# Sixteen stores of split expert weights, each given a wait on the expert loop's progress

## The chip, the cores and the metric

One Trainium2 chip, one of its cores. The time is the device time of one execution in microseconds (us). The kernel before took 1319.13 us, the median of three runs (1318.91 to 1320.59). The profiled execution took 1318.82 us.

## The reference, cut to what matters

A block of three parts on 2048 tokens of width 512: a mixture of experts, a state-space mixer with 8 groups, and the same mixture of experts again, with the same weights.

```python
def _L0_ffn_ref(x, gate_w, expert_w, expert_b):      # T = 2048, D = 512, E = 8 experts, top 2
    logits = jnp.einsum('td,ed->te', xf, gate_w)
    top_w, top_i = jax.lax.top_k(logits, TOPK)
    top_w = jax.nn.softmax(top_w.astype(jnp.float32), axis=-1).astype(x.dtype)
    gates = zeros((T, E)).at[arange(T)[:, None], top_i].set(top_w)
    y = jnp.einsum('td,edo->eto', xf, expert_w) + expert_b[:, None, :]
    return jnp.einsum('te,eto->to', gates, y)

x = L0_attn_hidden_states
x = x + 0.5 * _L0_ffn_ref(_layernorm(x), gate_w, expert_w, expert_b)
x = x + _L0_attn_ref(_layernorm(x), ...)             # projection, conv, scan over time, gating, projection
x = x + 0.5 * _L0_ffn_ref(_layernorm(x), gate_w, expert_w, expert_b)
```

## The kernel before, in words

**Precision.** A float32 matrix is split into two parts, HI (rounded to the matmul's format) and LO (the rest), and a product is the sum of three: HI by HI, HI by LO, LO by HI. In the first mixture the eight expert matrices are loaded once (`load_expert`, 1 MB each). ScalarE makes the HI parts (`w_hi`) and VectorE the LO parts (`w_low`, L597), both in SBUF: sixteen pieces of 1 MB. The second mixture does not split them again: the sixteen pieces are stored to DRAM in `keep_experts` (L432, tensors w_parts_hi and w_parts_lo) and brought back by `fetch_expert` (L426, from GpSimd's queue). What waits for those stores is one line in `last_pool`, far behind, at the end of the mixer: `pool.wait_ge(w_kept, 32 * NE)`.

**Expert loop.** The tokens are sorted by expert into 39 slot tiles of 128 rows (`SLOT_LOOPS` = 13 turns of `U` = 3). Below they are counted from 0 to 38. Each goes through five engines' queues, with three buffers of each kind in turn:

- GpSimd gathers its rows from xn_rows in DRAM with an indirect DMA (L615, "the gather", 256 KB). It is issued once TensorE has transposed the tile three before it, which frees the buffer.
- TensorE transposes it (L519, 4 matmuls, "the turn"). ScalarE and VectorE make its HI part (L592) and LO part (L748) out of PSUM.
- TensorE multiplies it by its expert's matrix (L530, 12 matmuls, "the product"), which counts up `product_done`. TensorE's order is: the turn of tile n+1, then the product of tile n. Ahead of a product it reads the number of the expert out of SBUF into a register (`value_load`).
- VectorE adds the bias and writes mix_y_sb (L757). It first waits for the store of the tile three before, `m.y_out[u]`.
- GpSimd scatters the result to pair_rows in DRAM with an indirect DMA (L609, "the scatter", 256 KB), behind the gather of the tile five later.

TensorE, ScalarE and VectorE run the loop as a hardware loop. GpSimd's part is written out. At the start of the loop TensorE adds `U` to `product_done`, so the count reads 3 + n when n tiles have been multiplied.

**SP's queue.** SyncE (SP) issues the ordinary DMAs, in the order in which they stand: the loads of the expert matrices and stores of the normalised rows, the bias (L458), then `keep_experts`, then `pick_up` (L444 and the lines ahead of it), which waits for all scatters of the first mixture and after which `read_back` reads pair_rows for the combination with the gates (L779). The mixer's first weight loads follow on the same queue. The program's order on SP is written by hand and nothing reorders it.

Of the kernel before, what the change touches and what calls it, by code (L numbers as in the profile page):

```python
# [43 lines left out]
U = 3  # L44
# [68 lines left out]
def build(nc, hidden, w_in, b_in, conv_w, conv_b, a_log, d_param, dt_bias, norm_w, w_out, b_out,  # L113
          mup, gate_w, expert_w, expert_b, out):
    ctx = ExitStack()
    with ctx:
# [311 lines left out]
        def keep_experts(sp, m):  # L428
            sp.wait_ge(m.w_lo_made, NE)
            for e in range(NE):  # L430
                for p in range(2):
                    sp.dma_start(w_parts[p][e * P:(e + 1) * P, :], m.w[p][:, e * KD * D:(e + 1) * KD * D].bitcast(F32)).then_inc(w_kept, 16)  # L432

        def pick_up(sp, m):
# [11 lines left out]
        def mix_sync(sp, m):  # L446
            nm = m.norm

            for q in range(NQ):
                for e in {0: (0, 1), 1: (2,), 2: (3, 4)}.get(q, ()):  # L450
                    load_expert(sp, m, e)
                sp.wait_ge(nm.xn_ready, nm.at(NT, (q + 1) * QT))
                sp.dma_start(xn_rows[q * BLK:(q + 1) * BLK, :].rearrange("(t p) d -> p t d", p=P), m.xn[:, q % 2, :, :]
                             ).then_inc(nm.stored[q % 2], 16)
            for e in range(5, NE):
                load_expert(sp, m, e)
            sp.wait_ge(params_T, 1)
            sp.dma_start(m.eb[:], expert_b.rearrange("e d -> (e d)").partition_broadcast(P)).then_inc(bias_in, 16)  # L458
            keep_experts(sp, m)
            pick_up(sp, m)  # L460
# [329 lines left out]
        m = mixes[0]  # L790
# [1419 lines left out]
```

## Time and profile before

| | us |
|---|---|
| median of three runs | 1319.13 |
| profiled execution, whole time | 1318.82 |
| its span on the core | 1316.8 |
| TensorE busy (matmul) | 1116.3 |
| VectorE busy | 984.3 |
| ScalarE busy | 568.4 |
| GpSimd busy | 304.1 |

The span is the time from the first to the last instruction on the core; 2.0 us of the execution lie around it. All instants are counted from the span's start. "Landing" of a DMA is the time from its issue until its semaphore shows that all bytes are there. A chain of waits is followed back from the last instruction: each piece is what released the next, so a piece that becomes shorter moves all behind it, unless something else is then late.

### The profile page before, as it was taken

How to read it: one execution, taken by the hardware profiler on the slowest of the kernel's cores; microseconds unless marked ns; L12 is line 12 of the kernel's file. 1: busy time of each engine (PE TensorE's matmuls, PEld its weight loads, DVE VectorE, ACT ScalarE, POOL GpSimd, SP SyncE). 2: the span in 40 equal slices, each digit the busy share in tenths (PEclk: the TensorE clock that was granted, in tenths of full speed). 3: DMA queues.
4: the chain of work that ended last, by engine and by line, in shares of the span. 5: the costliest groups of instructions: out<-in, count | busy, mean ns of one | idle time of the engine just before them, and what ended most of it. 6: DMA issues, size and time to landing. Idle time of an engine off the chain costs nothing.

```text
span 1316.8 us, 26372 instructions
## 1 busy us (share of the span) xinstructions
PE 1116.3 (85%) x7747; PEld 886.2 (67%) x7748; DVE 984.3 (75%) x1596; ACT 568.4 (43%) x1285; POOL 304.1 (23%) x280
## 2 busy tenths in 40 slices
PE   4368995395879999999999999999999997499980
PEld 2246784384657778778777777787777784378860
DVE  5843332977678999998999999989989997534436
ACT  5511110458645454555546464645455455111110
POOL 1034553120001111111111111121111122266640
PEclk9779998697889999999999999999999998699995
DMA  9679545566683434333442423243334325885439
GB/s 357 230 299 413 168 163 165 204 115 159 206 213 91 113 95 117 106 92 95 120 106 74 125 88 114 84 117 106 99 96 120 82 82 198 311 332 165 159 122 380
DMA packets 113935, 213.33 MB, mean 162 GB/s; under 512 B 13759, under 2 KB 41003, under 8 KB 109511
## 3 DMA queue, kind: packets, MB, share of 16 engines
q1 hardware_dynamic: 96688, 150.59, 36.8%
q0 software_dynamic: 16896, 61.88, 14.4%
q14 instruction: 52, 0.42, 0.1%
q8 instruction: 21, 0.34, 0.1%
q10 hardware_dynamic: 278, 0.10, 0.0%
HBM read 149.60 MB, written 62.91 MB: 161 GB/s over the span
## 4 chain that ended last, share of the span: by engine, by line
PE 53%; DVE 27%; issue 10%; ACT 5%; DMA 3%; DVEq 1%; POOL 1%; SPq 0%; ACTq 0%; POOLq 0%
PE bank L530 16%; PE bank L1172 10%; PE bank L1078 10%; DVE x_c L1376 7%; PE bank L1041 3%; DVE xres L779 3%; PE bank L1105 3%; DVE wts L1398 3%; PE bank L519 2%; DVE x_c L1459 2%; DVE xres L1450 2%; PE bank L1090 2%; PE bank L1135 1%; DVE w_lo L1358 1%; DMA pair_rows<-mix_y_sb,mix_place 1%
## 5 line engine op out<-in xcount | busy, mean ns | idle before, releaser
L1078 PE MATMUL bank<-xn_hi,w_hi 128*128 128x512 f32 x512 | 207.8, 406 | 4.7 <-DVE w_lo L1358 4.7
L1078 PE MATMUL bank<-xn_lo,w_hi 128*128 128x512 f32 x512 | 201.1, 393 | 0.0
L1078 PE MATMUL bank<-xn_hi,w_lo 128*128 128x512 f32 x512 | 201.1, 393 | 0.0
L757 DVE TENSOR_TENSOR mix_y_sb<-bank,mix_eb 128x512 f32<-128x512 f32 x78 | 54.0, 692 | 171.8 <-issue 95.5
L1172 PE MATMUL bank<-wo_hi,y_both 128*128 128x512 f32 x512 | 169.0, 401 | 2.5 <-DVE y_both L1372 1.4
L1398 DVE TENSOR_TENSOR_SCAN wts<-a_flat,ident 128x512 f32<-128x512 f32 x128 | 163.2, 1276 | 4.0 <-DMA a_flat<-a_rows 4.0
L592 ACT CAST mix_xg_T_hi<-bank 128x512 fp32r<-128x512 f32 x78 | 45.8, 587 | 256.7 <-PE bank L519 256.7
L1376 DVE SCALAR_TENSOR_TENSOR x_c<-x_raw,par,x_c 128x512 f32<-128x512 f32 x192 | 143.2, 760 | 10.7 <-DVE x_c L1376 0.9
L1514 POOL TENSOR_TENSOR rs_grp<-v_grp,minus_half 128x4 f32<-128x4 f32 x32 | 58.6, 1831 | 358.8 <-DVE v_grp L1427 358.8
L1508 POOL TENSOR_TENSOR c_ring<-c_ring,e_ring 128x512 f32<-128x512 f32 x32 | 56.8, 1775 | 340.4 <-DMA e_ring<-e_rows 181.7
L1078 PEld LDWEIGHTS bank<-xn_hi,w_hi 128*128 128x128 f32 x512 | 97.0, 189 | 30.1 <-DVE w_lo L1358 5.1
L1172 PEld LDWEIGHTS bank<-wo_hi,y_both 128*128 128x128 f32 x512 | 97.9, 191 | 23.6 <-DVE y_both L1372 1.8
L615 POOL DMA_INDIRECT mix_xg<-xn_rows,mix_table x78 | 78.3, 1004 | 143.1 <-PE bank L519 73.3
L1300 ACT ACTIVATE x_tok<-bank,dt_tok 128x64 f32<-128x64 f32 x512 | 108.7, 366 | 5.6 <-issue 2.1
L1078 PEld LDWEIGHTS bank<-xn_hi,w_lo 128*128 128x128 f32 x512 | 97.0, 189 | 20.7
L1078 PEld LDWEIGHTS bank<-xn_lo,w_hi 128*128 128x128 f32 x512 | 97.1, 190 | 18.6
L530 PE MATMUL bank<-mix_w_all,mix_xg_T_hi 128*128 x312 | 102.6, 411 | 2.8 <-DVE mix_y_sb L757 1.9
L1172 PE MATMUL bank<-wo_lo,y_both 128*128 128x512 f32 x256 | 101.1, 395 | 0.0
L609 POOL DMA_INDIRECT pair_rows<-mix_y_sb,mix_place x78 | 77.1, 989 | 59.7 <-DVE mix_y_sb L757 52.4
L1450 DVE SCALAR_TENSOR_TENSOR xres<-bank,rs_grp,xres 128x512 f32<-128x512 f32 x128 | 89.5, 739 | 0.8 <-PE bank L1172 0.5
L1421 DVE TENSOR_TENSOR wts<-wts,g_in 128x1024 f32<-128x1024 f32 x64 | 78.2, 1223 | 5.3 <-DVE b_dec L1410 0.2
L530 PE MATMUL bank<-mix_w_hi,mix_xg_T_hi 128*128 x156 | 66.1, 423 | 8.4 <-issue 8.3
(265 smaller groups left out, 2119.7 us busy)
## 6 DMA issues: line engine op xcount, KB each, us to landing
a_flat<-a_rows SPq DMA_DIRECT2D x128, 256.0 KB, 3.7
w_raw<-in_L_attn_W_in_dram SPq DMA_DIRECT2D x36, 256.0 KB, 3.9
mix_w_raw<-in_L_ffn_expert_w_dram SPq DMA_DIRECT2D x8, 1024.0 KB, 11.7
xn_rows<-mix_xn SPq DMA_DIRECT2D x8, 1024.0 KB, 7.6
w_parts_hi<-mix_w_hi SPq DMA_DIRECT2D x8, 1024.0 KB, 20.6
w_parts_lo<-mix_w_lo SPq DMA_DIRECT2D x8, 1024.0 KB, 22.9
mix_w_raw<-pair_rows SPq DMA_DIRECT2D x8, 1024.0 KB, 10.3
g_rows<-g_stage SPq DMA_DIRECT2D x16, 512.0 KB, 3.2
```

What stands on the lines that cost most here:

```text
L530: last = nc.tensor.matmul(out_banks[u][:], m.xg_T[px][:, u, k, :], m.weights(pw, e, k), start=(k == 0 and n == 0), stop=(k == KD - 1 and n ...
L609: nc.gpsimd.indirect_dma_start(pair_rows[:, :], bass.IndirectOffsetOnAxis(m.place[:, n:n + 1], 0), m.y_sb[:, n % U, :], None).then_inc(m.y ...
L615: nc.gpsimd.indirect_dma_start(m.xg[:, n % U, :], None, xn_rows[:, :], bass.IndirectOffsetOnAxis(m.table[:, n:n + 1], 0)).then_inc(m.xg_in ...
L1078: last = nc.tensor.matmul(banks[i % 2][:], w_grp[pw][:, i, k, :], xn[px][:, k, b.tb * BLK:(b.tb + 1) * BLK], start=(k == 0 and n == 0), st ...
L1172: last = nc.tensor.matmul(out_bank(b, i)[:], y_part[py][:, j, i * P:(i + 1) * P], wo[pw][:, j, :], start=(j == 0 and n == 0), stop=(j == C ...
L1300: last = nc.scalar.activation(x_tok[:, c, h * HD:(h + 1) * HD], half_banks[c // 2][:, first:first + HD], ACT.Copy, scale=dt_tok[:, ds(b.gr ...
L1376: ins = nc.vector.scalar_tensor_tensor(dst, src[:, k:k + BLK], w[k], dst, ALU.mult, ALU.add)
L1398: nc.vector.tensor_tensor_scan(wts[:, c, :], a_rep[:, c, :], ident4[:], 0.0, ALU.mult, ALU.add).then_inc(scan_done, 1)
L1421: nc.vector.tensor_tensor(w, w, g, ALU.mult).then_inc(wts_ready, 1)
L1450: nc.vector.scalar_tensor_tensor(row, out_bank(b, i)[:], rs_grp[:, b.par, i:i + 1], row, ALU.mult, ALU.add).then_inc(out_added, 1)
L1508: nc.gpsimd.tensor_tensor(c_ring[:, b.par, :], c_ring[:, b.par, :], e_ring[:, b.par, :], ALU.mult).then_inc(cdec_made, 1)
L1514: nc.gpsimd.tensor_tensor(rs_grp[:, b.par, :], v_grp[:], minus_half[:, 0:QT], ALU.pow).then_inc(rs_ready, 1)
```

## The change

Ahead of each of the sixteen stores SP now waits for `product_done` to reach 3 + 2k, where k = 2e + p is the store's number from 0 to 15. Store k is therefore issued when 2k tiles have been multiplied; the first only has the wait that it had before.

```diff
         def keep_experts(sp, m):
             sp.wait_ge(m.w_lo_made, NE)
             for e in range(NE):
                 for p in range(2):
+                    sp.wait_ge(m.product_done, U + 2 * (2 * e + p))
                     sp.dma_start(w_parts[p][e * P:(e + 1) * P, :], m.w[p][:, e * KD * D:(e + 1) * KD * D].bitcast(F32)).then_inc(w_kept, 16)
```

No instruction changes its place in any queue. SP's rows around the stores, before: the bias, the first stores, and the reading back that stands behind the last (w_parts are the stores, mix_w_raw the buffer read into).

```order
L458 DMA mix_eb<-in_L_ffn_expert_b_dram 128x4096 [waits params_T]
L432 DMA w_parts_hi<-mix_w_hi 128x2048 [waits mix_w_lo_made]
L432 DMA w_parts_lo<-mix_w_lo 128x2048
L444 DMA mix_w_raw<-pair_rows 128x4x512 [waits y_out2,y_out1,y_out0]
L444 DMA mix_w_raw<-pair_rows 128x4x512
```

The two kinds of store alternate, eight of each; here each kind is shown once. The same place after the change:

```order
L459 DMA mix_eb<-in_L_ffn_expert_b_dram 128x4096 [waits params_T]
L433 DMA w_parts_hi<-mix_w_hi 128x2048 [waits mix_product_done,mix_w_lo_made]
L433 DMA w_parts_lo<-mix_w_lo 128x2048 [waits mix_product_done]
L445 DMA mix_w_raw<-pair_rows 128x4x512 [waits y_out2,y_out1,y_out0]
L445 DMA mix_w_raw<-pair_rows 128x4x512
```

What moved is only the moment of issue of fifteen of the sixteen stores. Behind the last of them stands the wait for the scatters, as before.

## Rows read from the trace of the kernel before

**Rows 1.** The page, 40 slices: busy tenths of TensorE and the DMA engines.
```profile
PE   4368995395879999999999999999999997499980
DMA  9679545566683434333442423243334325885439
```
**Rows 2.** Chain of waits through the first expert loop: start us, us, what.
```profile
83.36 2.78 PE bank L530 x12
...
102.19 0.44 PE bank L519 x4
102.62 0.65 issue
103.27 3.07 PE bank L530 x12
...
139.39 2.78 PE bank L530 x12
...
207.28 2.79 PE bank L530 x12
...
210.51 5.61 PE bank L530 x24
...
221.06 8.21 DMA mix_w_raw<-pair_rows
```
**Rows 3.** Stretches: length, busy of PE, PEld, DVE, ACT, POOL, clock, DMA share, GB/s.
```profile
83.36:135.92 52.56, 44.97 (x210) 34.55 (x208) 16.76 (x26) 7.63 (x13) 25.43 (x26) 1.00 0.98 397
142.39:206.80 64.41, 64.41 (x321) 52.77 (x319) 25.78 (x40) 11.73 (x20) 38.17 (x39) 1.00 0.48 159
```
**Rows 4.** Landing of the last store, number 15, issued at 95.56 us.
```profile
DMA to landing us min/median/max: 38.0/38.0/38.0
```
**Rows 5.** Landing of the 12 gathers issued from 83.36 to 132 us.
```profile
DMA to landing us min/median/max: 8.9/10.3/10.8
```
**Rows 6.** Landing of the 13 gathers issued from 159 to 200 us.
```profile
DMA to landing us min/median/max: 3.3/3.3/4.1
```
**Rows 7.** Landing of the seven scatters issued from 100 to 130 us.
```profile
DMA to landing us min/median/max: 8.5/10.2/10.6
```
**Rows 8.** Landing of the 18 scatters issued from 144 to 200 us.
```profile
DMA to landing us min/median/max: 2.7/2.9/3.5
```
**Rows 9.** GpSimd in order of time, a gather and a scatter: start us, us.
```profile
94.75 0.97 POOL L615 DMA_INDIRECT mix_xg<-xn_rows,mix_table  x1 [0.74 <-PE bank L519]
...
122.14 0.99 POOL L609 DMA_INDIRECT pair_rows<-mix_y_sb,mix_place  x1 [1.84 <-DVE mix_y_sb L757]
```
**Rows 10.** VectorE in order of time, two results three tiles apart.
```profile
121.17 0.69 DVE L757 TENSOR_TENSOR mix_y_sb<-bank,mix_eb 128x512 f32<-128x512 f32 x1 [3.23 <-issue]
...
133.71 0.69 DVE L757 TENSOR_TENSOR mix_y_sb<-bank,mix_eb 128x512 f32<-128x512 f32 x1 [2.74 <-DMA pair_rows<-mix_y_sb,mix_place]
```
**Rows 11.** Landing of the gather issued at 94.75 us.
```profile
DMA to landing us min/median/max: 10.0/10.0/10.0
```
**Rows 12.** TensorE in order of time: two turns, and a product's first matmul.
```profile
93.88 0.60 PE L519 MATMUL bank<-ident,mix_xg 128*128 128x128 f32 x4
...
106.17 0.60 PE L519 MATMUL bank<-ident,mix_xg 128*128 128x128 f32 x4
107.23 0.49 PE L530 MATMUL bank<-mix_w_hi,mix_xg_T_hi 128*128 x1 [0.46 <-issue]
```
**Rows 13.** Landing of the first store, issued at 75.53 us.
```profile
DMA to landing us min/median/max: 3.9/3.9/3.9
```
**Rows 14.** Landing of the second store, issued at 75.91 us.
```profile
DMA to landing us min/median/max: 6.1/6.1/6.1
```
**Rows 15.** Ten microseconds of the second expert loop, columns as in rows 3.
```profile
1150.00:1160.00 10.00, 10.00 (x50) 8.17 (x50) 3.49 (x6) 1.76 (x3) 5.57 (x7) 0.97 1.05 381
```
**Rows 16.** Landing of the gathers from 1120 to 1180 us.
```profile
DMA to landing us min/median/max: 3.3/5.6/9.1
```
**Rows 17.** Chain of waits in the second expert loop.
```profile
1160.96 7.35 DMA pair_rows<-mix_y_sb,mix_place
...
1170.36 4.60 PE bank L530 x12
```

## The prediction

> **What bounds the kernel now.** I read the page first. TensorE is nearly always busy in the long middle, the mixer, which has no store of this kind. In the digits of the DMA engines [rows 1] the first slices are high, and slices 3 to 5 (66 to 165 us) hold the first expert loop, where TensorE's digits rise to 6, 8 and 9. The question is what happens there, so the next view is the chain of waits. From 77 to 216 us it is TensorE all the way, with the turn and the product in alternation [rows 2]. The chain shows two paces. From the product of tile 15 at 139.39 to that of tile 36 at 207.28 there are 21 tiles in 67.89 us, 3.233 us each: a product of 2.80 us or a little less, a turn of 0.44 us, no gap. From the product of tile 1 at 83.36 to that of tile 15 at 139.39 there are 14 tiles in 56.03 us, and the first 13 of them, up to 135.92, take 52.56 us, 4.04 us each. In a tile of that stretch the turn at 102.19 is followed by 0.65 us with nothing on TensorE, and the product takes 3.07 us [rows 2]. So the loop's first third is slower at the same work.
>
> The table of stretches says why it is not the clock: the granted clock is 1.00, the upper of the two levels (2.4 GHz), in both [rows 3]. What differs is the DMA: share 0.98 at 397 GB/s in the slow stretch, 0.48 at 159 GB/s in the fast one. All sixteen stores are issued between 75.5 and 95.6 us and the last lands 38.0 us after its issue, at 133.6 us [rows 4]. TensorE finds its pace again at the next tiles. In the same time a gather lands after 10.3 us (median), afterwards after 3.3 us [rows 5, 6], and a scatter after 10.2 us, afterwards 2.9 us [rows 7, 8].
>
> How a late landing reaches TensorE can be followed on two loops, each three tiles long because there are three buffers.
>
> The scatter's loop: a result of VectorE starts at 121.17 us, its scatter is issued at 122.14, it takes up to 10.6 us to land, and the result three tiles later, which reuses the buffer, starts at 133.71; the row names the scatter as what ended its wait [rows 7, 9, 10]. VectorE's order puts the LO part of the next tile but one right behind that result, and TensorE needs it for its product. With the median landing the loop is 0.97 + 10.2 + 0.97 = 12.1 us, over 3 tiles 4.05 us. That is the slow pace.
>
> The gather's loop: the turn at 93.88 frees the buffer, the gather is issued at 94.75 and lands 10.0 us later, and the turn that needs it starts at 106.17, 1.4 us after the landing, with a gap of 0.46 us behind it [rows 9, 11, 12]. This is 12.3 us, 4.1 us a tile. The two are so close that I can't say which is the last; both consist mostly of a landing. The loop is bound by its small DMAs in this stretch, and by TensorE in the other.
>
> **The change, part by part.** It adds fifteen waits that last, and moves the issue of fifteen stores of 1 MB. It moves nothing else.
>
> *What goes.* If no gather is late, the tiles from 83.36 to 139.39 us run at the fast pace. These are 14 tiles in 56.03 us; at 3.233 us they take 45.26 us. Gain: 10.8 us. Tile 0, ahead of these, stays as it is.
>
> *What each store costs in its new place.* Store k starts when 2k tiles are done, so one is issued in every 2 x 3.233 = 6.47 us. The cost of one on the DMA engines comes from the two stretches [rows 3]. Gather and scatter move 0.524 MB a tile, in the slow stretch 13 x 0.524 / 52.56 us = 130 GB/s; at the fast stretch's rate of 0.48 share for 159 GB/s this takes a share of 0.39. The stores have the other 267 GB/s with a share of 0.59. One store of 1.05 MB is then 3.9 us at that rate, and 2.3 us of all engines if they did nothing else. The first store, with no other in front, lands in 3.9 us, the second, 0.4 us behind it, in 6.1 us [rows 13, 14]. So a new store is gone before the next one comes. The load in the loop is 0.48 + 2.3 / 6.47 = 0.84 of the engines, under 1.
>
> *Whether a landing is late.* At the fast pace both loops may take 3 x 3.233 = 9.70 us. Less what is not landing, the gather may land after 9.70 - 0.87 - 1.42 = 7.4 us and the scatter after 9.70 - 1.94 = 7.8 us. Without stores they take 3.3 and 2.9 us [rows 6, 8]. Bounds for a gather that meets one store: from below 3.3 us; with the whole store ahead of it 3.3 + 2.3 = 5.6 us; from above, if it creeps as in the burst for the 6.1 us that a store may be there and then goes at its usual rate, 6.1 + (1 - 6.1/10.3) x 3.3 = 7.4 us. The same for a scatter: 2.9, 5.2 and 7.3 us. All lie within what is allowed, the gather's last one just at the edge. I take 5.6 and 5.2 us, because they follow from the engines' time, and no late tile from them. For one late tile near the start, where the buffers fill, I leave 0.3 us, somewhat less than half of the 0.8 us that a tile of the slow stretch costs. On the other side the end is zero: a store in its new place gives no gain of its own.
>
> The nearest rows to this state are in the second loop, where 8 MB of fetches are issued between the gathers. From 1150 to 1160 us the DMA engines are full (1.05, 381 GB/s) and TensorE is still busy 10.00 of 10 us [rows 15], while gathers land after 5.6 us in the median, 9.1 at most [rows 16]. A full DMA for a short time does not reach TensorE; a long one does. It is also a warning. A scatter of 7.35 us on the chain ends with a product of 4.60 us from 1170.36 instead of one of some 2.8 us [rows 17].
>
> The Trainium skill (DMA: Bandwidth & Descriptors, Queues, rings and completion order) states that each DMA engine takes turns between the queues it has work for, a whole packet from one before it changes to the next. By this rule a gather is delayed by a store as strongly when one store is queued as when sixteen are, for as long as it is there. It would make the upper of the three bounds the right one, and the sum would lie between the forecast, with the 7.4 us just kept, and the second rival.
>
> *What the waits hold up.* Behind the stores on SP stands the wait for all scatters. Store 15 is issued when 30 tiles are done. At the fast pace that is 83.36 + 29 x 3.233 - 0.44 = 176.7 us, and it lands by 183 us at the latest (6.1 us). The last two products end at 210.51 + 5.61 = 216.12 us [rows 2], then at 205.3 us. Nothing behind on SP's queue is held up, and the fetches of the second mixture come 900 us later. The end of the loop stays as it is: the last result, its scatter, then reading back in 8.21 us from 221.06 [rows 2], all 10.5 us earlier. From there to the end every step follows the one before, with no transfer fixed by an earlier stage, so I expect the gain to come through whole.
>
> *Sum.* 10.8 - 0.3 = 10.5 us. Against its own execution: 1318.82 - 10.5 = 1308.3 us, the span 1306.3. The median of the runs is 0.3 us above that execution, so the forecast is 1308.6 us.
>
> **The rivals.**
>
> *1. Partly late.* The stores come at the end of a product, together with the gather, so their meetings are not random. If 15 tiles are each late by 0.24 to 0.4 us, from less than a third to half of the full 0.81 us (4.04 - 3.23), 3.6 to 6 us are lost: 1312.2 to 1314.6 us. For it: the upper bound of 7.4 us is the allowed 7.4 us. Against it: TensorE's full ten microseconds beside full DMA engines [rows 15].
>
> *2. The price is per MB, not per crowd.* The burst costs 10.8 us for 16 MB, 0.67 us per MB, whatever the crowd. If each store delays the tile that it meets by this, 15 stores cost 10.1 us and the gain is 0.7 us: 1318.4 us, no change. For it: in the burst a gather's data waited its turn behind stores, and one store might be enough. Against it: a store alone is gone in about 4 us, and the gather has 7.4 - 3.3 = 4.1 us of room.
>
> *3. Slower.* A spread store stays for the whole 6.5 us until the next, and the loop never gets out of the slow pace. It decides as soon as gathers land after more than 7.4 us throughout. Then 30 tiles instead of 14 take 4.04 us: 30 x 0.81 = 24.3 us, less the 10.8 us of before, is 13.5 us: 1332.6 us. For it: the stores now lie in 30 tiles instead of 14. Against it: the load of 0.84.
>
> *4. It doesn't do what it says,* the stores pile up all the same or stand in front of reading back. The counts speak against it: store 15 is 22 us ahead of the loop's end. This has no share of its own.
>
> **How the numbers follow.** The forecast has 0.77, with a range of its own from 1307.0 to 1310.8 us (nothing lost at all, or 2 us lost, and half a microsecond of spread). Rival 1 has 0.13, rival 2 0.06, rival 3 0.04. A change under 0.2% (2.6 us), about what a measurement of this kernel can tell from none, is "same". Faster: 0.77 + 0.13 = 0.90, less 0.01 for a loss beyond rival 1, so 0.89. Same: 0.07. Slower: 0.04. The range goes from 1306.8 to 1313.4 us, into the better half of rival 1, and leaves out the rest.
>
> **What the new profile would show.** The chain through the loop has products every 3.23 us from tile 1 on, no issue piece of 0.6 us behind a turn, and the last product ends near 205.6 us. The DMA share is near 0.84 from 83 to 180 us. Gathers land after 3.3 to 6 us. The stores' issues lie some 6.5 us apart up to 177 us, each landing within 4 to 6 us. From reading back on everything is 10.5 us earlier and of the same length. The forecast is wrong if gathers land after more than 7.4 us, if issue pieces remain in every second tile, or if the loop gains its 10.8 us and the mixer gives them back.

## The result and the profile after

The changed kernel takes 1315.03 us, the median of six runs (1312.29 to 1316.77), beside 1319.56 us for the kernel before (six runs). The ratio is 0.9961, with a 95% interval of 0.9947 to 0.9976. The change helps, by 4.5 us and not by the 10.5 us of the forecast, and 1315.03 us lies above the range given, which ended at 1313.4 us. Repeated in a later job (e8 below) the ratio was 0.9965 (0.9952 to 0.9979).

The page after, the lines that answer to [rows 1] (busy tenths in 40 slices):

```profile
span 1313.6 us, 26373 instructions
PE   4369994596879999999999999999999997489970
DMA  9658875475583323333433334233424235884439
```

The DMA's digits are spread over slices 4 to 6 now, 8, 8, 7 where 9, 5, 4 stood. TensorE's digit in slice 4 is 9 and was 8. The chain of waits through the first expert loop (start us, us, what) answers to [rows 2]:

```profile
99.46 2.80 PE bank L531 x12
102.26 0.44 PE bank L520 x4
102.70 0.27 issue
102.97 3.06 PE bank L531 x12
106.03 0.44 PE bank L520 x4
...
205.77 5.61 PE bank L531 x24
...
216.31 7.75 DMA mix_w_raw<-pair_rows
```

The last products end at 205.77 + 5.61 = 211.38 us, 4.7 us earlier than before and 6 us later than forecast. A pair of tiles, from 99.46 to 106.46, takes 7.00 us, not 6.47: the second has 0.27 us of idle time ahead of its product and 3.06 us in it instead of 2.80. The product itself is not slower. The next rows show the turn and the product of the tile before it, which was on time:

```profile
98.86 0.60 PE L520 MATMUL bank<-ident,mix_xg 128*128 128x128 f32 x4
99.22 0.48 PE L531 MATMUL bank<-mix_w_hi,mix_xg_T_hi 128*128 x1
```

A product on time starts at 99.22, 0.24 us before its turn has ended at 99.46, and the chain leaves this overlap out of it. A late one has no overlap. The idle 0.27 us and the longer 0.26 us together are how late the product is, 0.5 us. From the second product to the end the loop takes 211.38 - 82.58 = 128.80 us; before it was 132.76 us, and with no slow tile it would be 122.0 us. The loss is spread thinly over the whole time of the stores: fifteen tiles, every second one, start their product 0.2 to 0.6 us late.

Landings of gathers, of scatters and of the stores with LO parts, in this order, while the stores run (84 to 182 us), which answer to [rows 5], [rows 7] and [rows 11, 14]:

```profile
DMA to landing us min/median/max: 3.9/4.9/5.5
...
DMA to landing us min/median/max: 2.8/4.0/4.8
...
DMA to landing us min/median/max: 4.1/5.1/5.5
```

Everything that the forecast said of the DMA is there: gathers at most 5.5 us where 5.6 was taken and 7.4 allowed, scatters at most 4.8 us for 5.2, stores gone in 4.1 to 5.5 us, a share of 0.87 for 0.84 (row below). No landing is late: each turn follows the product ahead of it without a gap, and each scatter that VectorE has to wait for landed 3 us or more before the product that it also waits for had ended. And yet every second tile is slow.

What stands between two products that the prediction did not count are the reads of the expert's number into a register (`value_load`, one on TensorE ahead of each product, one on VectorE ahead of each result). The table of one line shows them as TENSOR_LOAD, with durations in ns, min/median/max, and first and last start. Kernel before, TensorE's reads during the burst, after it, and in the second loop beside the fetches; then VectorE's, during the burst and after it:

```profile
L525 PEldq TENSOR_LOAD <-mix_emap_i x12: 786/1127/1242, 86.3 to 131.1; - x12
...
L525 PEldq TENSOR_LOAD <-mix_emap_i x20: 297/302/316, 144.8 to 205.8; - x20
...
L525 PEldq TENSOR_LOAD <-mix_emap_i x6: 299/310/463, 1146.5 to 1163.9; - x6
...
L756 DVEq TENSOR_LOAD <-mix_emap_i x13: 393/981/1459, 83.0 to 132.9; - x13
...
L756 DVEq TENSOR_LOAD <-mix_emap_i x20: 302/377/568, 142.4 to 203.7; - x20
```

The changed kernel, TensorE's reads while the stores run, then the single read ahead of the product at 102.97, and VectorE's ahead of the result at 100.17:

```profile
L526 PEldq TENSOR_LOAD <-mix_emap_i x30: 297/446/937, 84.6 to 184.6; - x30
...
L526 PEldq TENSOR_LOAD <-mix_emap_i x1: 928/928/928, 101.6 to 101.6; - x1
...
L757 DVEq TENSOR_LOAD <-mix_emap_i x1: 592/592/592, 99.2 to 99.2; - x1
```

A read of 0.30 us takes 1.13 us (median) in the burst, and up to 0.94 us in the changed kernel. Beside the fetches of the second loop, with the DMA engines just as full, it takes 0.31 us.

In the changed kernel the path can be followed with VectorE's rows in order of time:

```profile
100.17 0.69 DVE L758 TENSOR_TENSOR mix_y_sb<-bank,mix_eb 128x512 f32<-128x512 f32 x1 [2.43 <-issue]
100.78 0.68 DVE L749 TENSOR_TENSOR mix_xg_T_lo<-bank,mix_xg_T_hi 128x512 fp32r<-128x512 f32 x1
```

A product ends at 99.03, and SP issues a store at 99.06. VectorE reads its number (99.2, 0.59 us), adds the bias (100.17), makes the LO part (100.78 to 101.46); TensorE reads its own number (101.6, 0.93 us) and starts the product at 102.97, 0.44 us after the read. This path spans two tiles. TensorE's own work between the two products is a turn, a product and a turn, 0.44 + 2.80 + 0.44 = 3.68 us. Less the overlap of 0.24 us, the later product could start 3.44 us after the end of the first. The path takes 3.94 us, so the product is 0.5 us late. With reads of 0.38 and 0.30 us the path would take 3.1 us and be hidden. The two slow reads add 0.84 us, of which about 0.3 us had room.

### The profile page after: what moved, and what is told of

Same layout as the page of the kernel before. It is cut to its first block, busy times and chain, and to the rows that moved or that the text cites. A ratio compares the mean times of both kernels' runs of the same rounds, so it can differ in the third digit from the quotient of the medians.

```text
span 1313.6 us, 26373 instructions
## 1 busy us (share of the span) xinstructions
PE 1117.6 (85%) x7747; PEld 886.2 (67%) x7748; DVE 983.8 (75%) x1596; ACT 568.3 (43%) x1285; POOL 304.4 (23%) x280
## 4 chain that ended last, share of the span: by engine, by line
PE 53%; DVE 27%; issue 10%; ACT 5%; DMA 3%; DVEq 1%; POOL 1%; SPq 0%; ACTq 0%; POOLq 0%
PE bank L531 16%; PE bank L1173 10%; PE bank L1079 10%; DVE x_c L1377 7%; PE bank L1042 3%; PE bank L1106 3%; DVE xres L780 3%; PE bank L520 2%; DVE x_c L1460 2%; DVE wts L1399 2%; DVE xres L1451 2%; PE bank L1091 2%; PE bank L1136 1%; DMA pair_rows<-mix_y_sb,mix_place 1%; DVE w_lo L1359 1%
## 5 line engine op out<-in xcount | busy, mean ns | idle before, releaser
L1377 DVE SCALAR_TENSOR_TENSOR x_c<-x_raw,par,x_c 128x512 f32<-128x512 f32 x192 | 143.2, 760 | 10.7 <-DVE x_c L1377 0.9
## 6 DMA issues: line engine op xcount, KB each, us to landing
mix_w_raw<-pair_rows SPq DMA_DIRECT2D x8, 1024.0 KB, 10.2
```

The costliest lines, as they stand in the source:

```text
L1377: ins = nc.vector.scalar_tensor_tensor(dst, src[:, k:k + BLK], w[k], dst, ALU.mult, ALU.add)
```

## The experiments

Three theories went into the first four runs. A: reading SBUF by a store slows the register reads, which lie on this path of two tiles. B: the landings of gather and scatter, as in the prediction. C: DMA traffic slows TensorE's instruction stream in general. All ratios are to the kernel before on the same chip in the same job, with 95% intervals.

**e1, TensorE's read earlier.** The read of tile n stands ahead of the turn of tile n+1.

`slot_expert` is the `value_load`, and `early` is true in the first mixture. The loop's lines are shown; the turn of three tiles behind the loop is changed in the same way.

```diff
+                    e = slot_expert(i, u) if early else None
                     turn_slots(i + (u + 1) // U, (u + 1) % U)
-                    expert(i, u)
+                    expert(i, u, e)
```

> The changed kernel, but in the first expert loop TensorE's sequencer reads the expert's number of tile n into its register ahead of the turn of tile n+1 instead of right ahead of the product of tile n. Theory A (register reads): a store that reads SBUF slows this read from 0.30 us to as much as 0.94 us, and the read stands on a path over two tiles (result, LO part, read, product) that has no room. Moved ahead, it is off this path. A expects: the issue pieces of 0.2 to 0.4 us and the products of 3.04 us in every second tile go, period 3.23 to 3.3 us from tile 1 on, the last product ends near 205 us instead of 211.4, the whole 5 to 6.5 us below the changed kernel's 1315.0, so 1308.5 to 1310 us. Theory B (late landings of gather and scatter): no change, 1315 us. Theory C (DMA traffic slows TensorE's instruction stream in general): no change, 1315 us.

Measured: ratio 0.9899 (0.988 to 0.9918), median 1307.15 us beside 1321.38 us. The loop from its second product to the last takes 203.84 - 81.78 = 122.06 us, with a period of 3.23 or 3.24 us but for one of some 3.3 us. The ratio stands for 13.3 us (10.8 to 15.8), where the loop became 10.7 us shorter; what the rest is, if it is more than noise, stays open. The chain:

```profile
101.18 2.80 PE bank L537 x12
103.98 0.44 PE bank L520 x4
```

The stretch of 84 to 180 us (length, busy of PE, PEld, DVE, ACT, POOL, clock, DMA share, GB/s):

```profile
84.00:180.00 96.00, 96.00 (x477) 78.74 (x476) 37.42 (x59) 17.60 (x30) 58.03 (x60) 1.00 0.91 323
```

TensorE's reads:

```profile
L526 PEldq TENSOR_LOAD <-mix_emap_i x15: 322/587/1439, 85.3 to 130.9; - x15
```

The same stretch of the changed kernel:

```profile
84.00:180.00 96.00, 93.13 (x446) 73.84 (x446) 35.89 (x56) 16.43 (x28) 54.81 (x56) 1.00 0.87 302
```

TensorE is busy 96.00 of 96 us, where it was busy 93.13, although the reads are no faster (0.59 us in the median, one of 1.44) and the DMA is fuller. They only no longer stand in front of a product. B and C had expected no change and fall for this kernel: the gathers land after 5.4 us in the median here, 6.2 at most, later than in the changed kernel, and no tile waits for them.

**e2, both reads earlier.** As e1, and VectorE's read ahead of the LO part that precedes the result.

```diff
+                    e = slot_expert(i, u) if early else None
                     low(i + (u + 1) // U, (u + 1) % U)
-                    result(i, u)
+                    result(i, u, e)
```

> As e1, and VectorE's read of the expert's number in the first loop also stands one step earlier, ahead of the LO part that precedes the result. Theory A expects 0 to 1 us less than e1 (VectorE's read of 0.4 to 0.98 us is in front of the result on the same path, but the room that e1 made should cover most of it): 1308 to 1310 us. Theories B and C: 1315 us.

Measured: 0.9900 (0.988 to 0.9921), median 1306.43 us. Second product to the end 204.50 - 82.53 = 121.97 us. It is e1 again, as A said; once there is room, VectorE's read costs nothing.

**e6, only VectorE's read earlier.**

> The changed kernel with only VectorE's read moved ahead in the first loop. Theory A: the path result, LO part, TensorE's read, product loses VectorE's read of 0.3 to 0.6 us at its front, and that is about what the slow tiles are late by (0.2 to 0.4 us of issue, 0.25 us in the product). So most slow tiles go here too, and the total is 1 to 3 us above e1, below the changed kernel by 3 to 6 us. If only TensorE's read mattered: as the changed kernel.

Measured: 0.9937 (0.9923 to 0.9951), median 1311.25 us; the changed kernel in the same job (e8) 1314.08 us. Second product to the end 209.62 - 83.92 = 125.70 us: 3.1 of the 6.8 us that e1 removes. VectorE's read accounts for the smaller half of the loss. "Most slow tiles go" was too much: about half of the loss went, and the ratio is 0.0038 above e1's, 5 us, where 1 to 3 us were expected; the gain over the changed kernel is 2.8 us, just short of the 3 to 6 us.

**e4, no stores at all.** The sixteen stores are left out, and the second mixture's fetches read the unsplit matrices.

> The kernel before without the sixteen stores; the fetches of the second mixture read expert_w instead, so hi and lo are both the unsplit matrix there. It bounds what any placing of the stores can give. All theories: the first loop at 3.23 us a tile from tile 1 on, last product ending near 205.3 us, total 1308.0 to 1309.0 us if the gain comes through the mixer whole; if the mixer or the second loop gives some back, 1309 to 1312 us.

Measured: 0.9899 (0.9879 to 0.9919), median 1307.14 us, loop end at 204.96 us. The same as e1 and e2: with the read out of the way, sixteen spread stores are free. It also shows that the mixer passes the gain on. And it tells the slowness of the reads from their place. Both stand here where they stood before the change; TensorE's row:

```profile
L524 PEldq TENSOR_LOAD <-mix_emap_i x30: 297/305/322, 85.0 to 178.6; - x30
```

All thirty take 0.30 to 0.32 us, and no tile is late by more than 0.05 us.

**e3, copies inside DRAM in place of the stores.**

```diff
-sp.dma_start(w_parts[p][e * P:(e + 1) * P, :], m.w[p][:, e * KD * D:(e + 1) * KD * D].bitcast(F32)).then_inc(w_kept, 16)
+sp.dma_start(w_parts[p][e * P:(e + 1) * P, :].rearrange("p (k o) -> p k o", k=KD), expert_w[e].rearrange("(k p) o -> p k o", p=P)).then_inc(w_kept, 16)
```

> The changed kernel with each of the sixteen 1 MB stores replaced by a copy of 1 MB from expert_w in DRAM to the same place in DRAM, same issue points, same size; the split parts are not kept, so the second mixture multiplies by unsplit weights taken twice. Theory A: nothing reads SBUF but the scatters, so the register reads stay at 0.30 us and the loop runs at 3.23 us a tile: the loop ends near 205.5 us, total 1308 to 1310 us. Theory B and theory C: the DMA engines carry as much or more (DRAM read and write), the tiles stay slow in every second place: 1315 us or more.

Measured: 0.9909 (0.989 to 0.9928), median 1308.48 us, as A had it and not B or C. The profiled execution is the slowest of the five (1311.75 us), and it is less clean. TensorE's reads, VectorE's reads and the gathers' landings from 84 to 182 us, then one of VectorE's reads:

```profile
L526 PEldq TENSOR_LOAD <-mix_emap_i x29: 297/302/312, 86.1 to 180.8; - x29
...
L757 DVEq TENSOR_LOAD <-mix_emap_i x30: 300/314/1133, 83.7 to 181.1; - x30
...
DMA to landing us min/median/max: 3.2/6.8/8.7
...
L757 DVEq TENSOR_LOAD <-mix_emap_i x1: 1005/1005/1005, 116.6 to 116.6; - x1
```

TensorE's reads are all at 0.30 us with the DMA engines at 0.89. So a full DMA is not what slows them. The stores are, which read SBUF; the scatters read it too, and TensorE's reads beside them alone are not slow. VectorE's reads are another matter. In this execution 13 tiles are slow, by 0.1 to 0.5 us, all from 113 us on. The loop ends at 210.70 us and takes 126.6 us from its second product, 4.6 us too long where the changed kernel is 6.8 us too long; A had expected tiles at 3.23 us throughout. At the first slow tile VectorE waits for a scatter that lands 0.5 us after the product's end. Each of the other twelve has a read of VectorE's of 0.80 to 1.13 us on its path, like the one shown, which stands ahead of the product at 120.31, 0.5 us late. The twelve reads between these take 0.30 us, and their tiles are on time. This bears out the path of two tiles: one slow read is enough to use up its room. It does not bear out that only a store slows a read, for here there was none. Scatters were in flight for up to 8.1 us; whether they are the cause on VectorE was not tested.

**e5, the burst, both reads early.** The kernel before with the two edits of e2.

> The kernel before (all sixteen stores at once), with the expert's number read one step earlier on TensorE and VectorE in the first loop, as in e2. In the burst the loop of the scatter is result, 0.97 us, landing 10.2 us, 0.97 us of which about 0.9 is VectorE's register read. If landings and reads together set the slow pace of 4.04 us (theory AB), the reads leave the loop and the pace becomes (0.97 + 10.2 + 0.1) / 3 = 3.76 us in the stretch of 14 tiles: 3.5 to 4 us gained of the 10.8, loop end near 212 us. If the reads alone set it (theory A for the burst too): 3.23 us, loop end near 205.5 us, as good as e2. If landings alone with other fixed times (theory B): 4.0 us, loop end near 216 us, nothing gained.

Measured: 0.9987 (0.9974 to 0.9999), loop end at 214.81 us; second product to the end 132.00 us instead of 132.76. Theory B's number (4.0 us a tile) is the one that came: the 13 tiles up to 134.85 take 52.04 us. A part of the chain through the burst:

```profile
97.01 11.00 DMA mix_xg<-xn_rows,mix_table
108.01 0.13 issue
108.14 0.67 PE bank L519 x4
108.81 0.26 issue
109.06 12.11 DMA mix_xg<-xn_rows,mix_table
```

Its stretch, columns as above:

```profile
82.81:134.85 52.04, 44.99 (x209) 33.62 (x209) 17.70 (x26) 7.63 (x13) 25.52 (x26) 1.00 1.00 399
```

The chain now runs from gather to turn to gather, with three tiles for each. Taking away the reads did not shorten this loop, since the landings grew by as much (median 10.8 us instead of 10.3 for gathers, 11.3 instead of 10.2 for scatters). My 3.76 us took the landing as fixed. Here, with the DMA engines at a share of 1.00, it was not; my reading, which no further run tests, is that a faster loop only queues its transfers behind more of the burst.

**e8, the changed kernel again,** beside e5 to e7.

> The changed kernel as it is, on the same chip as e5 to e7, to have its ratio to the kernel before beside theirs. All theories: 0.995 to 0.998 of the kernel before; slow tiles in every second place, loop end near 211.4 us.

Measured: 0.9965 (0.9952 to 0.9979), median 1314.08 us, loop end at 211.35 us, and slow tiles as before. The result is not one of a single job.

**e7, e9, e10, e11: the second loop.** e7 makes both reads early in both loops, e9 in the second only, e10 repeats e2 and e11 repeats e7.

> The changed kernel with both reads moved ahead in both expert loops. In the second loop the reads take 0.31 us even while the fetches run, and its one stall is a scatter's landing behind a fetch, so theory A expects little more than e2: 0 to 2 us below it, 0.988 to 0.990 of the kernel before. A gain of over 2 us against e2 would say that the reads cost something in the second loop too.

> The changed kernel with both reads moved ahead in the second expert loop only; the first loop is as changed. It asks whether e7's 0.0033 against e2 is the second loop's. Theory A2 (the reads cost something there as well, since 8 MB of fetches and the scatters' own reading of SBUF slow VectorE's read to 0.5 us): the second loop, first product to last, takes 126.7 us as in e7 instead of 127.3 to 129.1, and the total is 1.5 to 2.5 us below the changed kernel: 0.9947 to 0.9953 of the kernel before. Rival (e7 against e2 was a difference between chips and jobs): 0.996 to 0.997, second loop 127.3 to 129.1 us. In both the first loop keeps its slow tiles, end near 211.4 us.

> e2 again beside e9 and e11. All theories: 0.990 of the kernel before, first loop ends near 204.5 us, second loop 127.3 to 129.1 us.

> e7 again beside e10. Theory A2: 1.5 to 2.5 us below e10. Rival: the same as e10 within 1 us.

| | edit | ratio (interval) | median us | second loop, first product to last, us |
|---|---|---|---|---|
| e7 | both loops | 0.9867 (0.9849 to 0.9885) | 1301.77 | 126.68 |
| e9 | second only | 0.9939 (0.9919 to 0.996) | 1310.88 | 125.76 |
| e10 | first only | 0.9911 (0.9891 to 0.9932) | 1307.82 | 128.68 |
| e11 | both loops | 0.9881 (0.9862 to 0.9901) | 1303.16 | 126.06 |

The last three ran in one job. The second loop is shorter by some 2 us wherever its reads are early (125.8 to 126.7 us, otherwise 127.3 to 129.1). Its slow tiles of up to 3.38 us are then 3.19 or 3.20 throughout. Its large stall stays: a scatter lands 10.69 us after issue in e11 and TensorE idles until 1161.63. The gain of e11 over e10, 4.7 us between medians, is larger than these rows show, and their intervals overlap; 2.6 us of it are shown by the loop's length, the rest is open. The same holds for e9, whose ratio is lower than the 0.9947 to 0.9953 expected; the changed kernel was not run beside it. My guess of 0 to 2 us for e7 was low: TensorE's reads in the second loop run at 0.31 us beside the fetches, but VectorE's take up to 0.59 us for the rest of the loop, and the path there has as little room. e7 and e11 are the best versions: the changed kernel's spread stores with the two reads one step earlier in both loops, 1.2 to 1.3% below the kernel before.

## Why the prediction was wrong

**Right: what the burst cost, and why.** The slow stretch, its 10.8 us and the landings that set it [rows 3, 5, 7]. e4, without stores, takes 122.05 us from its second product to its end where the prediction's arithmetic gives 122.0. e5 shows the gather's loop of three tiles on the chain, and no register read in it. The prediction left open whether gather or scatter closes the loop. In the kernel before it is the scatter. From tile 3 to tile 12 each scatter that VectorE waits for lands 0.4 to 1.4 us after the product has ended, and VectorE's read starts 0.1 to 0.2 us behind the landing. The turn follows the product ahead of it without a gap throughout, so no gather was late: the 1.4 us between landing and turn in [rows 11, 12] were room, not cost, and a gather was allowed more than the 7.4 us of the prediction. In e5 it is the gather. In the kernel before slow reads were part of the scatter's loop as well. The prediction's second 0.97 us of it, from the landing to the result, was read at the last slow tile [rows 10], where VectorE's read took 0.39 us; at the nine tiles before it the read took 0.93 to 1.00 us and this piece 1.5 to 1.6 us. That removing the reads gave so little back (132.00 us for the loop instead of 132.76) says that the full DMA was the bound.

**Right: the stores in their new place.** Load, landings and issue points. Store 15 is issued at 182.28 us, 5.6 us later than worked out, and holds up nothing. The forecast's 5.6 us for a gather beside a store is measured as 5.5 at most. The rule of turns by packets that the prediction cites (the Trainium skill, DMA: Bandwidth & Descriptors, Queues, rings and completion order) would, as the prediction used it, have put a gather at the 7.4 us of the upper bound; no gather of the changed kernel came near that.

**Wrong: the step "whether a landing is late".** Its arithmetic held and its conclusion did not follow. "All lie within what is allowed ... and no late tile from them" takes the two loops of three tiles, which run through a DMA, for the only paths that can make a product late. The path of two tiles on the engines has no DMA in it: product, VectorE's read, result, LO part, TensorE's read, product. It has some 0.3 us of room. The slow reads beside a store use it up and make a pair of tiles 0.2 to 0.6 us longer, 15 times. That is the term that was missing: 128.80 - 122.0 = 6.8 us, against 0.3 us set aside. 10.5 - (6.8 - 0.3) = 4.0 us; measured between medians 4.5 us, and 5.3 us in e8.

The sign of it could have been had from the trace. In the example that the prediction read for the slow stretch the product began at 107.23 after 0.46 us of idle time [rows 12], and the row named no releaser but "issue", that is, nothing that the profile counts as work. VectorE's row of the LO part that this product needs, and TensorE's read behind it, in the kernel before:

```profile
104.76 0.68 DVE L748 TENSOR_TENSOR mix_xg_T_lo<-bank,mix_xg_T_hi 128x512 fp32r<-128x512 f32 x1
```

```profile
L525 PEldq TENSOR_LOAD <-mix_emap_i x1: 1206/1206/1206, 105.6 to 105.6; - x1
```

I put it down to a wait in front of the turn. The read of 1.2 us fills the time between the LO part's end at 105.44 and the product. And the row taken for the nearest, full DMA engines with TensorE fully busy [rows 15], was of another kind: those transfers write SBUF, and beside them the read takes 0.31 us. It was not near in the one thing that counted. The warning that the prediction took from the second loop, a scatter on the chain [rows 17], was of a landing as well.

**Rival 1** came close in size (1312.2 to 1314.6 us, from 15 tiles with 0.24 to 0.4 us each; measured 6.8 / 15 = 0.45 us each) and was wrong in its mechanism, a late landing. Rivals 2 and 3 needed the DMA to be the bound in the new order, which e1 excludes: TensorE is fully busy beside the same stores.

**What the mixer and the second loop did.** The mixer passes the gain on: the first product of the second loop is 5.4 us earlier (1142.04 for 1147.41). Then the profiled executions differ by 1.9 us in the second loop, 127.25 us from first product to last before and 129.13 after, with the same code. Over ten profiles with this loop unchanged (before, after, e1 to e6, e8, e10) it is 127.25 to 129.13 us, with a landing of 7.3 to 8.5 us in the stall [rows 17]. It is the spread between executions, not the price of the change. Medians are to be compared, not the two profiles.

## What to carry to other kernels

Before counting a wait as hidden, list every path into the bottleneck's next instruction, those without a DMA too, and their room; a path with a third of a microsecond of room turns a small disturbance into a loss on every second pass. Spreading a burst helps only as far as the paths that it now meets all the time have room. A register read from SBUF belongs as early in the queue as its data allow: here one line moved gave more than the spreading itself, and neither was worth much alone (e5: 0.9987, the change: 0.9961, both: 0.990).

## What the runs showed of the hardware

A read of one number from SBUF into an engine's register takes 0.30 us on TensorE's queue without stores (e4) and 1.13 us (median) while 1 MB stores read SBUF without a break. On VectorE's queue it takes 0.30 to 0.57 us in the quiet stretch of the kernel before, and 0.98 us (median) in the burst. While transfers write SBUF at the full rate (second loop) or copy inside DRAM (e3), TensorE's stays at 0.30 to 0.31 us in the median; VectorE's took 0.80 to 1.13 us twelve times in e3. The duration depends on the read's place as well: put ahead of the turn, in e5, TensorE's take 0.30 to 0.59 us from 135 us on, where the last store has landed. The instructions that compute are not touched: a result on VectorE takes 692 ns in the burst and 692 ns over the whole kernel. The Trainium skill (SBUF — State Buffer, SBUF: two separate sides) states that a DMA cannot be slowed by a compute operation and vice versa. For the operations that compute this case agrees in the one direction that it shows, the 692 ns of a result beside the stores. A register read is slowed all the same, and it is no such operation. What in the reading of SBUF it shares with a store was not found.
